# The order of the projection jobs in a fused cross-attention: K jobs in turns with V and Q jobs

## The chip, the cores and the metric

One NeuronCore of one Trainium2 chip runs the whole program. The metric is the device time of one execution in microseconds. The engines named here are TensorE (PE in the profile, its weight loads PEld), VectorE (DVE), ScalarE (ACT), GpSimd (POOL) and the SyncE queue (SP) that issues the DMAs. Each engine works through its own instructions in order and waits on semaphores that the others raise.

## What is computed

Four layers over x of 32 batches x 100 tokens x 256, with a context of 32 x 361 x 192. Each layer adds its result to x.

```
x = x + xattn0(layernorm(x), context)        # 16 heads of 64
x = x + moe(layernorm(x))                    # 8 experts, the best 2
x = x + xattn1(layernorm(x), context, mask)  # has a second layernorm with gamma, beta
x = x + ffn(layernorm(x))                    # fake-quantised

# cross attention, per batch:
q = heads(x @ Wq); k = heads(context @ Wk); v = heads(context @ Wv)
attn = softmax(q k^T / 8)                    # 16 x 100 x 361
out  = (attn v) @ Wo + bo
```

The change is in the function that both attention layers use. The second call differs in that it has a mask (which is added while the maximum is taken) and the second layernorm.

## The kernel before

`attention_phase` (L63) treats the 32 batches one after the other. The body of batch b has 16 half steps (s = 0 to 15). In an even half step TensorE makes the scores of heads s and s+1 (L688), and the product with V of the pair four heads back (L715); in an odd one it transposes the probabilities of two heads (L697). VectorE takes the maxima in even half steps (`row_max`, L524 or L527) and in odd ones copies the transposed probabilities out of PSUM (`evac_pt`, L538) and inverts the row sums (`invert`, L532). ScalarE does both exps in the even half steps (L432). GpSimd multiplies the probabilities by the inverted sums (`normalise`, L326). In the first attention the next pair's scores wait for these exps, since the exps read the scores from PSUM; in the second they wait for the maxima only, since the masked scores are copied to SBUF.

Between these, each body projects the batch after it: 16 jobs, one in each half step, in the order of the list `JOBS`: eight K jobs (5 matmuls of 128x361 each, L648 to L652), two Q jobs (24 matmuls of 128x100, L659 to L661), six V jobs (5 matmuls of 128x512, L667 to L671). Two slots come on top: the transposition of the normalised x ("xt", L632, half step 4) and the output projection of the batch before ("o", 24 matmuls of 128x256, L728 to L730, half step 5). `step_slots` (L157) says what stands in a half step, and in which order; all engines go by it.

Every slot writes one of two PSUM banks, the ring, in turns: `slot_number` (L166) counts the slots through, and TensorE may begin one when the slot two before it is evacuated (`ring_free`, in `take_slot`, L621). What frees a bank differs. A V job is free when ScalarE has copied it (L420). xt is free when ScalarE has scaled it to SBUF (L404, or two instructions at L401 in the second attention); GpSimd splits it a half step later (`split_xt`, L316). K and Q jobs are kept as a high and a low half in 16 bits: ScalarE writes the high half (L413, L416), then VectorE the low half from the same bank (L508, L512), and only this frees it. "o" is free when VectorE has added the residual (`output_sum`, L546).

The order in the queues is written out by hand. On ScalarE (body, L449) the two exps of an even half step stand in front of that half step's slots; context halves follow in half step 3 (`context_hi`, L378), the copy of the attention output in half steps 2 and 10 (`evac_av`, L435). On VectorE (body, L581) the low halves are taken one half step late (the list `late`): in an odd half step they stand behind the two copies, the inversion and, in half steps 3 and 11, the low half of the attention output (`hidden_lo`, L543). Behind them stand pieces of the next layernorm (half steps 0, 1 and 3; the normalised x `xn` at L486) and in half step 5 the context's low half (L557). SP loads x and context two batches ahead and stores the result of b - 1 when the residual is added. The bodies 3 to 28 run in a hardware loop of two bodies per pass, the others are written out. Before body 0 the 16 jobs of batch 0 run once in the order of `JOBS` (the prologue), on the same ring.

Of the kernel before, what the change touches and what calls it, by code (L numbers as in the profile page):

```python
# [33 lines left out]
HEADS, HEAD = 16, 64  # L34
# [19 lines left out]

T_LAG, AV_LAG = 2, 4
PT_RING = 4
O_STEP, XT_STEP = 5, 4

LN_STEPS = (0, 1, 2, 3)
K_JOBS, Q_JOBS, V_JOBS = 8, 2, 6  # L60


def attention_phase(nc, name, x_in, x_out, ctx_main, ctx_rem, wq, wk_main, wk_rem, wv_main, wv_rem, wo,  # L63
# [5 lines left out]
    with ExitStack() as ctx:  # L69
# [81 lines left out]
        wo_his, wo_ready = sem("wo_his"), sem("wo_ready")  # L151


        JOBS = [("k", j) for j in range(K_JOBS)] + [("q", j) for j in range(Q_JOBS)] + [("v", j) for j in range(V_JOBS)]
        PER_BODY = len(JOBS) + 2

        def step_slots(s, project, output):  # L157

            out = [JOBS[s]] if project else []
            if output and s == O_STEP:  # L160
                out.append(("o", 0))
            if project and s == XT_STEP:
                out.append(("xt", 0))
            return out

        def slot_number(b, slot, kind):  # L166
# [30 lines left out]
        def wait_projected(eng, b, slot):  # L197

            if isinstance(b, int) and b == 0:
                wait_emptied(eng, 0, slot, "prologue")  # L200
            else:
                wait_emptied(eng, b - 1, slot, "first" if isinstance(b, int) and b == 1 else "mid")
# [20 lines left out]
        with nc.Block() as block:  # L223
# [246 lines left out]
            def _(dve):  # L470
# [30 lines left out]
                def job(n, par, slot, kind, b):  # L501

                    what, j = slot
                    bk, used = slot_number(b, slot, kind)
                    at = JOBS.index(slot)
                    dve.wait_ge(hi_done, hi_per_batch * n + at + 1)
                    if what == "k":
                        last = nc.vector.scalar_tensor_tensor(k_lo[:, par, j, :], ring_ps[bk][:, 0:KEYS], K_EVAC,  # L508
                                                              k_hi[:, par, j, :], ALU.mult, ALU.subtract)
                    else:  # L510
                        cols = slice(4 * SEQ * j, 4 * SEQ * (j + 1))
                        last = nc.vector.scalar_tensor_tensor(q_lo[:, par, cols], ring_ps[bk][:, 0:4 * SEQ], Q_EVAC,  # L512
                                                              q_hi[:, par, cols], ALU.mult, ALU.subtract)
                    last.then_inc(ring_free[bk], 1)
# [66 lines left out]
                def body(b, par, half, kind):  # L581
                    late = []
                    for s in range(HEADS):
                        if s % 2 == 0:
                            row_max(b, s)
                        else:
                            for h in (s - 1 - T_LAG, s - T_LAG):
                                if h >= 0:
                                    evac_pt(b, h)
                                elif kind != "first":  # L590
                                    evac_pt(b - 1, HEADS + h)
                            invert(b, s - 1)
                        if s == AV_LAG - 1 and kind != "first":
                            hidden_lo(b - 1, 1)
                        if s == 8 + AV_LAG - 1:
                            hidden_lo(b, 0)
                        for slot in late:
                            if slot[0] in "kq":
                                job(b + 1, 1 - par, slot, kind, b)
                            if slot[0] == "o":  # L600
                                output_sum(b - 1, 1 - par, half if par == 1 else half - 1, kind, b)
                        late = step_slots(s, kind != "last", kind != "first")
                        if kind != "last":
                            if s == 0:
                                layernorm_stats(b + 1, 1 - par, half if par == 0 else half + 1)
                            if s == LN_STEPS[1]:
                                layernorm_apply(b + 1, 1 - par)
                            if s == 5 and kind != "penultimate":
                                context_stack_lo(b + 2, par)
                            if s == LN_STEPS[3] and second_ln:  # L610
                                layernorm_apply2(b + 1)
# [8 lines left out]
            def _(pe):  # L620
# [15 lines left out]
                def job(slot, par, kind, n, b):  # L636

                    what, j = slot
                    bk = take_slot(slot, kind, b)
                    if slot == ("k", 0):  # L640
                        pe.wait_ge(c_los, n + 1)
                        pe.wait_ge(c_ready, n + 1)
                    if slot == ("q", 0):
                        pe.wait_ge(xt_ready, n + 1)
                    if what == "k":
                        cols = slice(P * j, P * (j + 1))
                        out = ring_ps[bk][:, 0:KEYS]
                        nc.tensor.matmul(out, wkv_hi[:, 0, cols], c_hi[:, par, :], start=True, stop=False)  # L648
                        nc.tensor.matmul(out, wkv_hi[:, 0, cols], c_lo[:, par, :], start=False, stop=False)  # L649
                        nc.tensor.matmul(out, wkv_lo[:, 0, cols], c_hi[:, par, :], start=False, stop=False)  # L650
                        nc.tensor.matmul(out, wkv_rem_hi[:, 0, cols], c_stack[:, par, :], start=False, stop=False)  # L651
                        last = nc.tensor.matmul(out, wkv_rem_lo[:, 0, cols], c_stack[:, par, :], start=False, stop=True)  # L652
                    if what == "q":
                        for g in range(4):
                            out = ring_ps[bk][:, SEQ * g:SEQ * (g + 1)]
                            for t in range(2):
                                w = slice(INNER * t + P * (4 * j + g), INNER * t + P * (4 * j + g + 1))
                                xs = slice(SEQ * t, SEQ * (t + 1))
                                nc.tensor.matmul(out, wq_hi[:, w], xt_hi[:, xs], start=(t == 0), stop=False)  # L659
                                nc.tensor.matmul(out, wq_hi[:, w], xt_lo[:, xs], start=False, stop=False)  # L660
                                last = nc.tensor.matmul(out, wq_lo[:, w], xt_hi[:, xs], start=False, stop=(t == 1))  # L661
                    if what == "v":
                        t, c = j // 2, j % 2
                        rows = LAST_KEYS if t == 2 else P
                        keys, cols = slice(P * t, P * t + rows), slice(512 * c, 512 * (c + 1))
                        out = ring_ps[bk][0:rows, :]
                        nc.tensor.matmul(out, c_hi[:, par, keys], wkv_hi[:, 1, cols], start=True, stop=False)  # L667
                        nc.tensor.matmul(out, c_hi[:, par, keys], wkv_lo[:, 1, cols], start=False, stop=False)
                        nc.tensor.matmul(out, c_lo[:, par, keys], wkv_hi[:, 1, cols], start=False, stop=False)
                        nc.tensor.matmul(out, c_stack[:, par, keys], wkv_rem_hi[:, 1, cols], start=False, stop=False)  # L670
                        last = nc.tensor.matmul(out, c_stack[:, par, keys], wkv_rem_lo[:, 1, cols], start=False, stop=True)  # L671
                    last.then_inc(ring_full[bk], 1)

                def scores(b, par, h0):

                    if h0 == 0:
                        wait_projected(pe, b, ("q", Q_JOBS - 1))
                    if not (isinstance(b, int) and b == 0 and h0 == 0):
                        if second_ln:
                            pe.wait_ge(max_done, PAIRS * b + h0 // 2)  # L680
                        else:
                            pe.wait_ge(exp_done, HEADS * b + h0)
                    j = h0 // 2
                    cols = slice(SEQ * j, SEQ * (j + 1))
                    for k, (q, keys) in enumerate(((q_hi, k_hi), (q_hi, k_lo), (q_lo, k_hi))):
                        for r in range(2):
                            rows = slice(HEAD * r, HEAD * (r + 1))
                            last = nc.tensor.matmul(score_ps[0:SEQ, r, 0:KEYS], q[rows, par, cols], keys[rows, par, j, :],  # L688
                                                    start=(k == 0), stop=(k == 2))
                    last.then_inc(score_full, 1)  # L690
# [1341 lines left out]
```

## Time and profile before

| | us |
|---|---|
| median of 3 runs | 3476.72 (3474.73 to 3477.69) |
| the profiled execution | 3479.92 |
| its span | 3477.6 |
| busy in the span: TensorE, VectorE | 2825.9 (81%), 1967.5 (57%) |
| busy: ScalarE, GpSimd | 1595.3 (46%), 1087.7 (31%) |

The profile is one execution. The first attention ends near 1231 us, the second runs from about 2010 to 3280. In the views, a line has the start and the length in us, the engine, the line of the kernel and the operation with its tiles; what stands in brackets is the idle time of that engine just before, and what ended it. The length of a matmul is modelled and overlaps the next one's start, so the distance of starts is what counts. On VectorE and ScalarE too an instruction is started a little before the one ahead of it has ended by its record. `x2` behind a line is the number of instructions that it merges.

### The profile page before, as it was taken

Reading aid. Unit: us, or ns where it says so; the run is one execution under the profiler, and the core shown is the slowest. Engines: PE = TensorE matmul, PEld = TensorE weight load, DVE = VectorE, ACT = ScalarE, POOL = GpSimd, SP = SyncE. Lnnn points to the kernel's source line nnn. Section 1 sums busy time; section 2 is a strip of 40 time slices with the busy share of each in tenths; the row PEclk is TensorE's granted clock in tenths of the full one; section 3 lists DMA queues with packets and bytes.
Section 4 is the critical chain, followed back from the end, with each engine's and each line's share of the span. In section 5 each row is a group of like instructions: output and inputs, shape, how many; then the busy total and the mean of one; then the engine's idle time right before and its main releaser. Section 6 shows DMA issues by size and latency. Waiting matters only on the chain. (4 is left out here: it accounts for less than half of the span.)

```text
span 3477.6 us, 78732 instructions
## 1 busy us (share of the span) xinstructions
PE 2825.9 (81%) x25545; PEld 1843.3 (53%) x25546; DVE 1967.5 (57%) x5006; ACT 1595.3 (46%) x4199; POOL 1087.7 (31%) x1909
## 2 busy tenths in 40 slices
PE   6999899899899821698999859888888888888646
PEld 3665566566566611465666435555556555555422
DVE  4666666666666657322222345666666666666497
ACT  4555455454455422433333344555554554555233
POOL 3333333333333300122222233333333333333212
PEclk9999999999999955799999779999999999999765
DMA  2000000000000053200000420000000000000201
GB/s 73 16 20 13 14 19 13 14 20 13 13 19 15 5 169 110 66 30 26 28 28 29 149 88 15 15 14 19 13 13 15 19 13 13 15 18 9 68 0 38
DMA packets 80236, 111.71 MB, mean 32 GB/s; under 512 B 9066, under 2 KB 66362, under 8 KB 79626
## 3 DMA queue, kind: packets, MB, share of 16 engines
q1 hardware_dynamic: 74666, 95.48, 8.8%
q0 software_dynamic: 5472, 14.95, 1.4%
q8 instruction: 59, 0.97, 0.1%
q14 instruction: 39, 0.32, 0.0%
HBM read 86.54 MB, written 23.86 MB: 32 GB/s over the span
## 5 line engine op out<-in xcount | busy, mean ns | idle before, releaser
L326 POOL TENSOR_SCALAR att_probs<-att_probs,att_rinv 100x361 f32<-100x361 f32 x1024 | 577.1, 576 | 1350.2 <-DVE att_rinv L532 1347.1
L538 DVE COPY att_pt<-att_ptps 128x300 f32<-128x300 f32 x1024 | 433.1, 464 | 335.6 <-PE att_ptps L697 334.6
L432 ACT ACTIVATE att_probs<-att_masked,att_negmax 100x361 f32<-100x361 f32 x512 | 301.5, 590 | 473.0 <-DVE att_negmax L524 470.9
L432 ACT ACTIVATE att_probs<-att_score,att_negmax 100x361 f32<-100x361 f32 x512 | 283.1, 558 | 393.6 <-DVE att_negmax L527 393.6
L524 DVE CUSTOM_DVE_ANT_0 att_masked<-att_score,att_maskb 100x361 f32<-100x361 f32 x512 | 252.7, 532 | 252.1 <-PE att_score L688 249.0
L715 PE MATMUL att_av<-att_pt,att_v 128*64 128x100 f32 (+1 forms) x6144 | 379.1, 258 | 3.0 <-DVE att_pt L538 2.8
L527 DVE TENSOR_REDUCE att_negmax<-att_score 100x2 f32<-100x722 f32 x256 | 231.8, 906 | 227.3 <-PE att_score L688 227.3
L648 PE MATMUL att_ring<-att_c_hi,att_wkv_hi 128*128 128x361 f16 x512 | 170.6, 333 | 230.1 <-DVE att_k_lo L508 204.3
L697 PE MATMUL att_ptps<-att_ident,att_probs 100*128 100x100 f32 x3072 | 353.0, 250 | 3.2 <-POOL att_probs L326 2.6
L715 PEld LDWEIGHTS att_av<-att_pt,att_v 128*64 128x64 f32 (+1 forms) x6144 | 278.6, 137 | 142.6 <-issue 136.6
L697 PEld LDWEIGHTS att_ptps<-att_ident,att_probs 100*128 100x128 f32 x3072 | 310.4, 141 | 54.2 <-POOL att_probs L326 6.2
L413 ACT ACTIVATE att_k_hi<-att_ring 128x361 f16<-128x361 f32 x512 | 236.4, 467 | 194.9 <-PE att_ring L652 192.2
L1387 DVE TENSOR_TENSOR experts_z<-experts_bank,experts_up 128x408 f32<-128x408 f32 x114 | 66.4, 583 | 381.2 <-ACT experts_up L1326 381.2
L508 DVE SCALAR_TENSOR_TENSOR att_k_lo<-att_ring,att_k_hi 128x361 f16<-128x361 f32 x512 | 268.4, 524 | 20.5 <-ACT att_k_hi L413 19.5
L420 ACT ACTIVATE att_v<-att_ring 128x512 f32<-128x512 f32 (+1 forms) x384 | 226.7, 590 | 93.1 <-PE att_ring L671 92.1
L648 PEld LDWEIGHTS att_ring<-att_c_hi,att_wkv_hi 128*128 128x128 f16 x512 | 49.6, 97 | 298.1 <-DVE att_k_lo L508 255.0
L1440 PE MATMUL experts_bank<-moe_w_hi,experts_xt_hi 128*128 x456 | 158.0, 346 | 55.5 <-issue 55.5
L688 PE MATMUL att_score<-att_k_hi,att_q_hi 64*100 64x361 f16 x1024 | 182.7, 354 | 5.9 <-ACT att_probs L432 5.6
L1326 ACT ACTIVATE experts_up<-experts_bank 128x408 f32<-128x408 f32 x114 | 58.2, 510 | 254.0 <-PE experts_bank L1443 254.0
L652 PE MATMUL att_ring<-att_c_stack,att_wkv_rem_lo 128*128 128x361 f16 x512 | 167.4, 327 | 0.0
L651 PE MATMUL att_ring<-att_c_stack,att_wkv_rem_hi 128*128 128x361 f16 x512 | 167.0, 326 | 0.0
L649 PE MATMUL att_ring<-att_c_lo,att_wkv_hi 128*128 128x361 f16 x512 | 167.0, 326 | 0.0
(280 smaller groups left out, 6746.5 us busy)
## 6 DMA issues: line engine op xcount, KB each, us to landing
route_w_stage<-in_moe_w SPq DMA_DIRECT2D x64, 316.0 KB, 3.4
att_c_main<-in_ctx_main SPq DMA_DIRECT2D x64, 180.5 KB, 2.6
att_c_rem<-in_ctx_rem SPq DMA_DIRECT2D x64, 180.5 KB, 2.6
rows<-att_out SPq DMA_DIRECT2D x64, 100.0 KB
sum_y<-moe_y SPq DMA_DIRECT2D x10, 640.0 KB, 9.6
att_x<-in_x SPq DMA_DIRECT2D x32, 100.0 KB
route_x<-rows SPq DMA_DIRECT2D x5, 640.0 KB, 5.6
moe_xn<-route_xn SPq DMA_DIRECT2D x5, 640.0 KB, 3.8
```

The source lines that it names most:

```text
L326: nc.gpsimd.tensor_scalar(probs[:, h % 4, 0:KEYS], probs[:, h % 4, 0:KEYS], rinv[:, h:h + 1], 1.0, ALU.mult, ALU.mult).then_inc(norm_done, 1)
L413: nc.scalar.activation(k_hi[:, par, j, :], ring_ps[bk][:, 0:KEYS], ACT.Copy, scale=K_EVAC).then_inc(hi_done, 1)
L420: last = nc.scalar.activation(v_sb[0:rows, par, t, 512 * c:512 * (c + 1)], ring_ps[bk][0:rows, :], ACT.Copy, scale=V_EVAC)
L432: nc.scalar.activation(probs[:, h % 4, 0:KEYS], src, ACT.Exp, scale=sign, bias=negmax[:, h:h + 1], accum_out=rowsum[:, h:h + 1]).then_inc( ...
L508: last = nc.vector.scalar_tensor_tensor(k_lo[:, par, j, :], ring_ps[bk][:, 0:KEYS], K_EVAC, k_hi[:, par, j, :], ALU.mult, ALU.subtract)
L524: last = nc.vector.tensor_tensor_reduce(masked[:, r, :], score_ps[0:SEQ, r, 0:KEYS], maskb[:, :], -1.0, 3.0e38, ALU.add, ALU.min, negmax[: ...
L527: last = nc.vector.tensor_reduce(negmax[:, h0:h0 + 2], score_ps[0:SEQ, :, 0:KEYS], AX.X, ALU.max, negate=True)
L538: nc.vector.tensor_copy(pt_sb[:, h % PT_RING, :], pt_ps[h % 2][:, 0:KEY_TILES * SEQ]).then_inc(pt_done, 1)
L648: nc.tensor.matmul(out, wkv_hi[:, 0, cols], c_hi[:, par, :], start=True, stop=False)
L688: last = nc.tensor.matmul(score_ps[0:SEQ, r, 0:KEYS], q[rows, par, cols], keys[rows, par, j, :], start=(k == 0), stop=(k == 2))
L697: last = nc.tensor.transpose(pt_ps[h % 2][:, SEQ * t:SEQ * (t + 1)], probs[:, h % 4, P * t:P * (t + 1)], ident[0:SEQ, 0:SEQ])
L715: last = nc.tensor.matmul(out, v_sb[0:rows, par, t, HEAD * h:HEAD * (h + 1)], pt_sb[0:rows, h % PT_RING, SEQ * t:SEQ * (t + 1)], start=(t ...
```

## The change

The list of jobs now takes a K job and one of V0, V1, V2, V3, Q0, Q1, V4, V5 in turns: K jobs in the even half steps, the others in the odd ones. xt moves from half step 4 to 6, output from 5 to 8; both are even, and both now stand in front of the half step's job rather than behind it. The number that VectorE waits for on `hi_done` follows the new order (`SPLIT_JOBS`). VectorE adds the residual in the half step of the output itself, right behind the maxima, not one half step late. GpSimd's `split_xt` follows xt (half step 7). TensorE waits for K6 ahead of the scores of heads 0 and 1 and for K7 ahead of those of heads 14 and 15; the wait on the last Q job remains. The prologue goes by the same list. Nothing else is changed, and all banks, tiles, instructions and DMAs are as before.

```diff
--- before.py
+++ after.py
@@ -54,7 +54,7 @@
 
 T_LAG, AV_LAG = 2, 4
 PT_RING = 4
-O_STEP, XT_STEP = 5, 4
+O_STEP, XT_STEP = 8, 6
 
 LN_STEPS = (0, 1, 2, 3)
 K_JOBS, Q_JOBS, V_JOBS = 8, 2, 6
@@ -151,16 +151,20 @@
         wo_his, wo_ready = sem("wo_his"), sem("wo_ready")
 
 
-        JOBS = [("k", j) for j in range(K_JOBS)] + [("q", j) for j in range(Q_JOBS)] + [("v", j) for j in range(V_JOBS)]
+        OTHERS = [("v", 0), ("v", 1), ("v", 2), ("v", 3), ("q", 0), ("q", 1), ("v", 4), ("v", 5)]
+        JOBS = [job for j in range(K_JOBS) for job in (("k", j), OTHERS[j])]
+        SPLIT_JOBS = [job for job in JOBS if job[0] != "v"]
         PER_BODY = len(JOBS) + 2
 
         def step_slots(s, project, output):
 
-            out = [JOBS[s]] if project else []
+            out = []
             if output and s == O_STEP:
                 out.append(("o", 0))
             if project and s == XT_STEP:
                 out.append(("xt", 0))
+            if project:
+                out.append(JOBS[s])
             return out
 
         def slot_number(b, slot, kind):
@@ -502,7 +506,7 @@
 
                     what, j = slot
                     bk, used = slot_number(b, slot, kind)
-                    at = JOBS.index(slot)
+                    at = SPLIT_JOBS.index(slot)
                     dve.wait_ge(hi_done, hi_per_batch * n + at + 1)
                     if what == "k":
                         last = nc.vector.scalar_tensor_tensor(k_lo[:, par, j, :], ring_ps[bk][:, 0:KEYS], K_EVAC,
@@ -581,8 +585,11 @@
                 def body(b, par, half, kind):
                     late = []
                     for s in range(HEADS):
+                        now = step_slots(s, kind != "last", kind != "first")
                         if s % 2 == 0:
                             row_max(b, s)
+                            if ("o", 0) in now:
+                                output_sum(b - 1, 1 - par, half if par == 1 else half - 1, kind, b)
                         else:
                             for h in (s - 1 - T_LAG, s - T_LAG):
                                 if h >= 0:
@@ -597,9 +604,7 @@
                         for slot in late:
                             if slot[0] in "kq":
                                 job(b + 1, 1 - par, slot, kind, b)
-                            if slot[0] == "o":
-                                output_sum(b - 1, 1 - par, half if par == 1 else half - 1, kind, b)
-                        late = step_slots(s, kind != "last", kind != "first")
+                        late = now
                         if kind != "last":
                             if s == 0:
                                 layernorm_stats(b + 1, 1 - par, half if par == 0 else half + 1)
@@ -637,7 +642,7 @@
 
                     what, j = slot
                     bk = take_slot(slot, kind, b)
-                    if slot == ("k", 0):
+                    if slot == JOBS[0]:
                         pe.wait_ge(c_los, n + 1)
                         pe.wait_ge(c_ready, n + 1)
                     if slot == ("q", 0):
@@ -675,6 +680,9 @@
 
                     if h0 == 0:
                         wait_projected(pe, b, ("q", Q_JOBS - 1))
+                        wait_projected(pe, b, ("k", K_JOBS - 2))
+                    if h0 == HEADS - 2:
+                        wait_projected(pe, b, ("k", K_JOBS - 1))
                     if not (isinstance(b, int) and b == 0 and h0 == 0):
                         if second_ln:
                             pe.wait_ge(max_done, PAIRS * b + h0 // 2)
```

## Rows read from the trace of the kernel before

**Rows 1.** Stretches: bounds, length, busy PE, PEld, DVE, ACT, POOL, clock, DMA
```profile
85.00:1180.00 1095.00, 993.90 (x9850) 659.56 (x9848) 675.39 (x1438) 552.72 (x1556) 392.08 (x702) 0.98 0.05 15
2135.00:3205.00 1070.00, 944.58 (x9384) 627.62 (x9382) 665.14 (x2122) 549.95 (x1510) 399.94 (x727) 0.99 0.05 15
```

**Rows 2.** TensorE's waits, 100 to 1180, then 2250 to 3200: total, times, longest
```profile
PE att_ring L648 <- DVE att_k_lo L508: 89.7, 110, 1.3
PE att_ring L632 <- DVE att_k_lo L508: 9.0, 29, 0.3
PE att_ring L648 <- DVE att_k_lo L508: 92.2, 100, 1.3
PE att_ring L632 <- DVE att_k_lo L508: 20.0, 25, 0.8
```

**Rows 3.** Order of time, first layernorm instruction of a body: start, length
```profile
152.80 0.42 DVE L480 BATCH_NORM_STATS2 att_stats<-att_x 100x6 f32<-100x256 f32 x1
...
189.74 0.42 DVE L480 BATCH_NORM_STATS2 att_stats<-att_x 100x6 f32<-100x256 f32 x1
...
1127.43 0.42 DVE L480 BATCH_NORM_STATS2 att_stats<-att_x 100x6 f32<-100x256 f32 x1
...
2210.97 0.42 DVE L480 BATCH_NORM_STATS2 att_stats<-att_x 100x6 f32<-100x256 f32 x1
...
3168.75 0.42 DVE L480 BATCH_NORM_STATS2 att_stats<-att_x 100x6 f32<-100x256 f32 x1
```

**Rows 4.** Stretch behind K5's wait, columns as in rows 1
```profile
613.10:616.00 2.90, 2.90 (x12) 1.78 (x13) 0.67 (x1) 0.47 (x1) 2.00 (x4) 0.51 0.00 0
```

**Rows 5.** Order of time, one body of the first attention: start, length
```profile
600.24 0.35 PE L688 MATMUL att_score<-att_k_hi,att_q_hi 64*100 64x361 f16 x2
...
601.51 0.33 PE L648 MATMUL att_ring<-att_c_hi,att_wkv_hi 128*128 128x361 f16 x1
...
602.28 0.68 PE L697 MATMUL att_ptps<-att_ident,att_probs 100*128 100x100 f32 x6
...
603.66 0.36 PE L688 MATMUL att_score<-att_k_hi,att_q_hi 64*100 64x361 f16 x2
...
603.96 1.12 POOL L326 TENSOR_SCALAR att_probs<-att_probs,att_rinv 100x361 f32<-100x361 f32 x2 [0.36 <-DVE att_rinv L532]
...
604.10 1.59 DVE L486 TENSOR_SCALAR att_xn<-att_x,att_mv,att_rstd 100x256 f32<-100x256 f32 x1
...
605.61 0.89 DVE L527 TENSOR_REDUCE att_negmax<-att_score 100x2 f32<-100x722 f32 x1
...
607.87 0.36 PE L688 MATMUL att_score<-att_k_hi,att_q_hi 64*100 64x361 f16 x2
...
608.59 0.57 DVE L543 SCALAR_TENSOR_TENSOR att_ot_lo<-att_av,att_ot_hi 128x400 f16<-128x400 f32 x1 [0.59 <-ACT att_ot_hi L438]
...
609.09 0.53 DVE L508 SCALAR_TENSOR_TENSOR att_k_lo<-att_ring,att_k_hi 128x361 f16<-128x361 f32 x1
...
609.67 0.33 PE L648 MATMUL att_ring<-att_c_hi,att_wkv_hi 128*128 128x361 f16 x1 [0.47 <-DVE att_k_lo L508]
```

**Rows 6.** Order of time, bodies of the second attention
```profile
2604.09 0.74 ACT L401 ACTIVATE att_xt<-att_ring,att_gbs 128x100 f32<-128x100 f32 x2
...
2627.09 0.36 PE L688 MATMUL att_score<-att_k_hi,att_q_hi 64*100 64x361 f16 x2
...
2631.16 0.36 PE L688 MATMUL att_score<-att_k_hi,att_q_hi 64*100 64x361 f16 x2
...
2634.58 0.36 PE L688 MATMUL att_score<-att_k_hi,att_q_hi 64*100 64x361 f16 x2
...
2640.29 0.53 DVE L508 SCALAR_TENSOR_TENSOR att_k_lo<-att_ring,att_k_hi 128x361 f16<-128x361 f32 x1
```

**Rows 7.** Order of time, a body before the first attention's loop
```profile
119.16 1.19 POOL L326 TENSOR_SCALAR att_probs<-att_probs,att_rinv 100x361 f32<-100x361 f32 x2 [0.38 <-DVE att_rinv L532]
...
119.41 0.51 DVE L486 TENSOR_SCALAR att_xn<-att_x,att_mv,att_rstd 100x256 f32<-100x256 f32 x1
```

## The prediction

> **What bounds the kernel now.** I read the stretches first: in both attention phases TensorE is busy 91% and 88% of the time at a granted clock of 0.98 and 0.99, VectorE 62%, ScalarE 50%, GpSimd 36% [rows 1]. So TensorE sets the pace, and what can be won is its idle time and its half-speed time. The waits of TensorE come second: all its matmul waits are for the low half of a projected K (`k_lo`, L508), in front of a K job (L648) and in front of the x transposition (L632): 98.7 us in 29 bodies, 3.4 per body, in the first attention, 112.2 us in 25 bodies, 4.5 per body, in the second [rows 2]. A body (one batch) lasts 36.9 us where the clock stays up; over the loop's 26 bodies of the first attention the mean is (1127.43 - 152.80)/26 = 37.5, over 25 of the second (3168.75 - 2210.97)/25 = 38.3 [rows 3]. The difference from 36.9 is clock: behind the longest K wait TensorE runs 2.9 us at 0.51 of the clock, the 1.2 GHz level [rows 4]; that costs half of 2.9, 1.5 us, and 10 bodies of the first phase would make 10 x 1.5/26 = 0.6 per body, which is the difference. In the second I take a quarter of the bodies, 0.4.
>
> So TensorE's own work is at least 36.9 - 3.4 = 33.5 per body; a wait also costs some 0.08 of restart around what the view books (five waits: 0.4). I take **33.1** as the work with the waits gone, and with the clock up. That is the end of the range on the good side: (37.5 - 33.1) x 26 + (38.3 - 33.1) x 30 and some 10 us for the four bodies outside the loop = 114 + 156 + 10 = 280 us less.
>
> **What changes.** No instruction is added or removed: the same 5 matmuls per K or V job, the same evacuations, the same DMAs from SP. 18 ring slots per body as before, so the banks alternate as before, with K and V/Q in turns. The eight K jobs stood in eight successive half steps, each needing ScalarE and VectorE before its bank was free two slots later. Now two half steps lie between K jobs, and the slot between them is one that ScalarE alone frees (six V) or that VectorE frees later (two Q). A pair of half steps with two K jobs takes 2634.58 - 2631.16 = 3.42, one with two V jobs 2631.16 - 2627.09 = 4.07 [rows 6]; a K+V pair is the mean, 3.74, so TensorE has 0.3 us more in each pair in which the softmax chain and `k_lo` can go on. The added waits in `scores` (K6 at pair 0, K7 at pair 14) are for jobs of the body before, two half steps old or more: nothing, unless `k_lo` of K7 were a whole body late.
>
> **What is late next, first attention.** I walk the new order with the durations of one old body, t = 0 at its first scores (600.24) [rows 5].
> 1. Pair 0: K0 starts at 1.27, its transposes at 2.04, scores 2 at 3.42 before; with V0 for K1 at 3.74. The VectorE chain behind it is untouched by what TensorE does: `xn` starts at 3.86 and holds VectorE to 5.37, the maximum then starts at 5.37, and scores 4 is released by exp 2.26 later, at 7.63, as before. Due at 3.74 x 2 = 7.48: 0.15 late (this wait is in the old body too). So half steps 0 to 3 take the same time as before, with two V jobs done in place of two K jobs.
> 2. K2 needs the bank of K1, whose `k_lo` stands on VectorE behind the hidden split (L543), which waits for ScalarE: L543 at 8.35, `k_lo` at 8.85, K released 0.58 later, at 9.43 [rows 5]. Due at 7.63 + 1.27 = 8.90. **0.5 of the wait stays.**
> 3. The maximum of pair 4 starts near 9.3, after that `k_lo`; ScalarE is through with both exps 2.1 later (an estimate just inside the 2.26 of step 1), at 11.4, K2's `k_lo` starts 0.5 after that, then the context split (L557, 0.6), so the maximum of pair 6 starts near 13.0 and its exps leave ScalarE at 15.1. Only then does ScalarE evacuate xt (L404), which now stands in half step 6, behind exp 6 and 7; xt is out near 15.5. V3 takes xt's bank. TensorE gets there at scores 6 (11.93) + 1.27 + xt 0.2 + K3 0.77 + transposes 0.52 = 14.7 (0.52 is what is left of a K+K pair of 3.42; xt, two transposes for their six, estimated from it). **A new wait of 0.8.** Before, this wait lay under K5's 1.27.
> 4. Output in half step 8: needs K3's `k_lo`, out 16.6, due near 18. No wait. Its 24 matmuls (2.6 us) give VectorE and ScalarE time to catch up. VectorE waits for it in `output_sum` behind the maximum of pair 8; what stands behind that (two copies of transposed probs) needs transposes that TensorE does 0.8 us (K4) later, so nobody is late. K4 to K7, Q and V4, V5 are due 0.2 to 1 us behind their banks: nothing, say 0.1.
> Sum: 33.1 + 0.15 + 0.5 + 0.8 + 0.1 is 34.7; counted forward, eight pairs of 3.74, output and xt 2.9 and the waits make 34.4. I take **34.5**, without clock falls, because no two waits now stand within 3 us of each other as the xt and K5 waits did. (37.5 - 34.5) x 26 = 78, and four bodies at the ends with 2 us each, 8: **86 us**.
>
> The one term here that could go either way is `xn`. In the old body it took 1.59 us, starting 0.14 after GpSimd's normalisation [rows 5]; in a body before the loop 0.51, starting 0.25 after it [rows 7]. The new order leaves the instructions ahead of both as they were, so I keep 1.59. The Trainium skill (SBUF — State Buffer, "Who interferes with whom") says that VectorE in a two-port mode and GpSimd take the shared port pair as a whole and that the one that issues first keeps the other out; the trace agrees (1.59 = GpSimd's 1.1 and then some 0.5). By that rule a shift of 0.1 us in the order would take 1.08 away; that is a rival below.
>
> **Second attention.** Same walk, t = 0 at 2631.16. `xn` is short here, but two more statistics follow. `k_lo` of K1 starts at 2640.29, t = 9.13 [rows 6], K2 is released at 9.71; due at 7.48 + 1.27 = 8.75. **1.0 stays.** The maximum of pair 4 is at 9.9, exp leaves ScalarE at 12.2, `k_lo` of K2 12.7, context split 13.1 to 13.7, the maximum of pair 6 13.7, exp 14.8, out of ScalarE at 16.0. The xt evacuation takes 0.74 here [rows 6], so V3 is released at 16.85; due at scores 6 (9.71 - 1.27 + 3.74 = 12.2) + 2.76 = 14.95. **1.9 new.** Behind output, K6 (hidden split in half step 11) and V4 (behind Q1) 0.2 and 0.1. Together 3.2 against 4.5 + 0.4 before: 33.1 + 3.2 = 36.3, counted forward 35.9; I take **36.0** and leave the clock falls at 0.4, since a wait of 1.9 in one piece is much like the 0.8 + 1.3 of before. (38.3 - 36.4) x 30 = **57 us**.
>
> Unknown from both sides: V3's wait in the second phase may be 0 (if ScalarE is earlier than I count) to 3.2 (if the context split and the exps slip by another maximum of 1.0 and a split of 0.3): 57 becomes 114 or 18. The K2 waits may be 0 or double: 45 us either way. The prologues: K+V pairs instead of K pairs on the ring, the same work with TensorE near full use in both; 0, between +4 and -4 us.
>
> **Sum.** The profiled execution took 3479.9 us (span 3477.6); 86 + 57 = 143 less gives 3336.8. The median of the runs is 3.2 below the profiled one: **3334 us**.
>
> **Rivals.**
> - *A: nearly all waits go.* The order spaces the K jobs and the other engines catch up. For: VectorE is busy only 62% [rows 1], and the xt wait would need exactly the queue order I assume. Against: steps 2 and 3 rest on queue positions that the trace shows. 3476.7 - 0.85 x 280 = 3239. Chance 0.15.
> - *B: `xn` gets in ahead of GpSimd* in the first attention, 0.51 in place of 1.59. K2's wait goes and the rest starts earlier: about 1.1 per loop body, 29 us: 3305. The skill's rule above is what it hangs on. Chance 0.13.
> - *C: the clock falls in most bodies of the second attention* behind V3's wait of 1.9: 0.75 of 30 bodies x 1.5 = 34 us, and in half of the first's 26, 20 us: 3334 + 54 = 3388. For: the half-speed stretch of now stands right behind the longest wait, that of K5 [rows 4]. Against: with 2.1 us of waits close together it fell only in a quarter of those bodies. [...] Chance 0.17.
> - *D: slower.* The clock falls twice per body, behind K2's wait and behind V3's: 3.0 us per body. The first attention then stays where it is (34.5 + 3.0 = 37.5), its end bodies lose 4, and the second has 36.0 + 3.0 = 39.0 against 38.3: 21 us more, in all 3501. It decides from about 1.8 falls per body. For it speaks that each wait is followed by K or V matmuls at once; against it that the waits of 0.5 in the old body leave the clock up. Chance 0.04.
> - *E: nothing gained:* ScalarE's exps, not the ring, are what TensorE waits for, 3476. Scores 4 is released by exp at the same time in both orders; but the later pairs have slack. Chance 0.04.
> The forecast itself 0.47.
>
> A measurement of this kernel can tell from no change what is more than about 0.2% (7 us) away. Faster: all but D and E and their neighbours, 0.92; same 0.03; slower 0.05. The range takes in B, C and most of the way to A: 3255 to 3400; it leaves out about half of A, D and E.
>
> **What would show it.** The waits of TensorE in the new profile: a K2 wait for `k_lo` of 0.5 and 1.0; V3 (L667) waiting for ScalarE's xt (L404, L401) 0.8 and 1.9; no wait in front of K5 to K7 or output; body starts 34.5 and 36.0 to 36.4 apart; `xn` at 1.58 in the loop. Wrong it is if TensorE waits for `xt_hi`, for exp in the later pairs, or if the granted clock falls under 0.97.

## The result, and the profile after

The changed kernel takes 3309.71 us (median of 4 runs, 3308.93 to 3314.55) against 3477.07 us of the kernel before (4 runs): a ratio of 0.9523, 95% interval 0.9506 to 0.9539, 167 us less. The forecast was 3334 us, 143 less. The profiled execution took 3308.93 us, its span is 3306.1; its lines stand 4 to 8 higher in the code than before (L508 is L512, L648 is L653, L667 is L672).

The stretches of both attention phases in the kernel after (columns as in rows 1):

```profile
85.00:1100.00 1015.00, 982.32 (x10016) 670.61 (x10014) 692.09 (x1459) 561.78 (x1577) 397.26 (x710) 1.00 0.06 16
2060.00:3040.00 980.00, 906.06 (x9189) 616.00 (x9186) 663.43 (x2076) 534.62 (x1475) 390.43 (x709) 1.00 0.05 16
```

TensorE is busy 97% and 92% where it was 91% and 88% [rows 1], and the clock is up. What it still waits for, from 100 to 1100 us (29 bodies) and from 2150 to 3050 (25 bodies):

```profile
PE att_ring L672 <- ACT att_xt L408: 19.0, 29, 0.7
PE att_ring L653 <- DVE att_k_lo L512: 12.4, 26, 0.5
```

```profile
PE att_ring L672 <- ACT att_xt L405: 44.0, 25, 1.9
PE att_ring L653 <- DVE att_k_lo L512: 22.9, 25, 0.9
```

That is two waits per body in place of five [rows 2]: K2 for the low half of K1 (0.48 and 0.92 us), and V3 (L672) for xt to be out of its bank (in the loop's bodies 0.70 and 1.76 us). The starts of the first and the last body of the loop, in either attention:

```profile
146.04 0.42 DVE L484 BATCH_NORM_STATS2 att_stats<-att_x 100x6 f32<-100x256 f32 x1
...
1035.50 0.42 DVE L484 BATCH_NORM_STATS2 att_stats<-att_x 100x6 f32<-100x256 f32 x1
```

```profile
2073.00 0.42 DVE L484 BATCH_NORM_STATS2 att_stats<-att_x 100x6 f32<-100x256 f32 x1
...
3007.01 0.42 DVE L484 BATCH_NORM_STATS2 att_stats<-att_x 100x6 f32<-100x256 f32 x1
```

26 bodies each: 34.2 and 35.9 us, against 37.5 and 38.3 [rows 3]. The chain that makes V3 wait, in a body of the second attention in order of time:

```profile
2406.57 0.54 DVE L512 SCALAR_TENSOR_TENSOR att_k_lo<-att_ring,att_k_hi 128x361 f16<-128x361 f32 x1 [0.19 <-ACT att_k_hi L417]
...
2407.14 0.56 DVE L561 TENSOR_TENSOR att_c_stack<-att_c_rem,att_c_stack 64x361 f16<-64x361 f32 x1
2407.37 0.39 PE L637 MATMUL att_ring<-att_ident,att_xn 100*128 100x100 f32 x2
...
2407.73 0.54 DVE L528 CUSTOM_DVE_ANT_0 att_masked<-att_score,att_maskb 100x361 f32<-100x361 f32 x1
...
2408.37 0.68 PE L705 MATMUL att_ptps<-att_ident,att_probs 100*128 100x100 f32 x6
...
2408.84 0.60 ACT L436 ACTIVATE att_probs<-att_masked,att_negmax 100x361 f32<-100x361 f32 x1 [1.82 <-PE att_ptps L705]
...
2410.02 0.74 ACT L405 ACTIVATE att_xt<-att_ring,att_gbs 128x100 f32<-128x100 f32 x2
...
2410.81 0.39 PE L672 MATMUL att_ring<-att_wkv_hi,att_c_hi 128*128 128x512 f16 x1 [1.76 <-ACT att_xt L405]
```

xt is in its bank at about 2407.6. ScalarE has nothing to do for 1.82 us before its exp at 2408.84, yet it takes xt out only at 2410.02, since the order puts xt behind the two exps, and these wait for maxima that VectorE begins after K2's low half and the context split.

Where the time of the two profiled spans went (3477.6 - 3306.1 = 171.5): from the first layernorm instruction of the prologue to that of the last body, 94.4 us less in the first attention (1155.3 to 1060.9) and 70.3 in the second (1188.1 to 1117.7); the stretch between them is 1.2 longer; behind the last of these instructions it is 8.0 less. Most of that last piece is clock. Before, then after:

```profile
3206.00:3281.00 75.00, 62.33 (x588) 41.17 (x586) 41.82 (x136) 30.42 (x87) 21.16 (x39) 0.91 0.02 6
```

```profile
3043.00:3111.00 68.00, 56.73 (x585) 38.73 (x583) 41.78 (x134) 30.87 (x88) 21.73 (x41) 0.99 0.02 6
```

The same work (588 and 585 matmuls) takes 75 us at 0.91 of the clock and 68 us at 0.99; the missing clock is 6.8 us of the one stretch and 0.7 of the other.

### The profile page after: what moved, and what is told of

It reads as the page before. It is cut to its first block and busy times, and to the rows that moved or that the text cites. A ratio compares the mean times of both kernels' runs of the same rounds, so it can differ in the third digit from the quotient of the medians.

```text
span 3306.1 us, 78798 instructions
## 1 busy us (share of the span) xinstructions
PE 2775.1 (84%) x25545; PEld 1844.7 (56%) x25546; DVE 1989.6 (60%) x5006; ACT 1593.7 (48%) x4199; POOL 1087.0 (33%) x1909
## 5 line engine op out<-in xcount | busy, mean ns | idle before, releaser
L330 POOL TENSOR_SCALAR att_probs<-att_probs,att_rinv 100x361 f32<-100x361 f32 x1024 | 595.0, 592 | 1171.5 <-DVE att_rinv L536 1168.4
L705 PEld LDWEIGHTS att_ptps<-att_ident,att_probs 100*128 100x128 f32 x3072 | 320.0, 140 | 41.7 <-POOL att_probs L330 7.0
L512 DVE SCALAR_TENSOR_TENSOR att_k_lo<-att_ring,att_k_hi 128x361 f16<-128x361 f32 x512 | 270.1, 527 | 87.6 <-ACT att_k_hi L417 84.5
L653 PE MATMUL att_ring<-att_c_hi,att_wkv_hi 128*128 128x361 f16 x512 | 167.5, 327 | 66.1 <-DVE att_k_lo L512 38.8
L672 PE MATMUL att_ring<-att_wkv_hi,att_c_hi 128*128 128x512 f16 (+1 forms) x384 | 149.4, 389 | 74.6 <-ACT att_xt L405 54.3
L655 PE MATMUL att_ring<-att_c_hi,att_wkv_lo 128*128 128x361 f16 x512 | 163.5, 319 | 0.0
```

What stands on the lines that cost most here:

```text
L330: nc.gpsimd.tensor_scalar(probs[:, h % 4, 0:KEYS], probs[:, h % 4, 0:KEYS], rinv[:, h:h + 1], 1.0, ALU.mult, ALU.mult).then_inc(norm_done, 1)
L705: last = nc.tensor.transpose(pt_ps[h % 2][:, SEQ * t:SEQ * (t + 1)], probs[:, h % 4, P * t:P * (t + 1)], ident[0:SEQ, 0:SEQ])
```

## The experiments

Each ran on one chip beside the kernel before; us are medians of four executions (two in the last two rows), with the ratio to the kernel before and its 95% interval. The edits are cut to what matters and stand against the changed kernel.

| run | us | ratio |
|---|---|---|
| changed kernel | 3309.7 | 0.9523 (0.9506 to 0.9539) |
| list alone | 3383.8 | 0.9736 (0.9720 to 0.9753) |
| moves alone | 3438.9 | 0.9896 (0.9880 to 0.9913) |
| xt first on ScalarE | 3219.8 | 0.9262 (0.9247 to 0.9278) |
| K low half first on VectorE | 3302.3 | 0.9494 (0.9478 to 0.9510) |
| both | 3182.0 | 0.9156 (0.9140 to 0.9171) |
| xn first | 3288.7 | 0.9460 (0.9445 to 0.9476) |
| all three | 3180.7 | 0.9148 (0.9132 to 0.9163) |
| output in half step 4 | 3284.6 | 0.9444 (0.9429 to 0.9460) |
| K low half first, K6 longer | 3351.9 | 0.9641 (0.9613 to 0.9669) |
| changed kernel, K6 longer | 3344.9 | 0.9621 (0.9593 to 0.9649) |

**The two halves of the change, each alone**

```diff
-O_STEP, XT_STEP = 8, 6
+O_STEP, XT_STEP = 5, 4
...
-            out = []
+            out = [JOBS[s]] if project else []
...
-            if project:
-                out.append(JOBS[s])
```

With this the job stands in front of xt and output again, and `output_sum` is back one half step behind output, as in the kernel before; the list is the new one.

> The alternating job list alone, with xt in half step 4 and output in half step 5, both behind the job, as in the kernel before. Theory (the ring waits set the gain): V2 now takes K2's bank with only xt between them, and waits for K2's low half, some 1.6 us per body in the first attention and 2.1 in the second; K3 and V3 need nothing. Body 35.2 in the first and 36.0 in the second attention, against 34.2 and 35.9 of the changed kernel: 3335 us, and up to 3375 if the clock falls behind V2's wait. Rival (only the spacing of the K jobs matters, the place of xt and output does not): 3310, as the changed kernel.

Measured 3383.8 us, above the range. The waits are in the predicted places; these are two of one body of the second attention:

```profile
2444.46 0.33 PE L650 MATMUL att_ring<-att_c_hi,att_wkv_hi 128*128 128x361 f16 x1 [0.92 <-DVE att_k_lo L510]
2447.99 0.61 PE L669 MATMUL att_ring<-att_wkv_hi,att_c_hi 128*128 128x512 f16 x1 [1.90 <-DVE att_k_lo L510]
```

V2 (L669) waits 1.90 us for K2's low half, and its first matmul is booked with 0.61 us in place of the 0.39 of the row above from the changed kernel; those behind it start 0.43 us apart, in the kernels at full clock 0.22: half speed, the 1.2 GHz level. I call that a fall of the clock. Bodies are 34.9 us in the first attention (35.1 with the three in which the clock fell), near the 35.2 counted, and 37.6 in the second, where 36.0 was counted: the clock fell in all 26 of its loop bodies. What a fall costs can be read where bodies with and without one stand side by side: 1.4 to 1.7 us, mostly 1.5. So the place of xt and output is worth 74 us on top of the list, about half of it clock (26 x 1.5 = 39). The alternation alone brings 91.

```diff
-        JOBS = [job for j in range(K_JOBS) for job in (("k", j), OTHERS[j])]
+        JOBS = [("k", j) for j in range(K_JOBS)] + [("q", j) for j in range(Q_JOBS)] + [("v", j) for j in range(V_JOBS)]
...
-                        wait_projected(pe, b, ("k", K_JOBS - 2))
-                    if h0 == HEADS - 2:
-                        wait_projected(pe, b, ("k", K_JOBS - 1))
```

> xt and output moved to half steps 6 and 8, in front of the job, with the old list (eight K jobs first). Theory: the K jobs keep their waits, K3 and K4 with 0.5 each, and K7 now waits for xt's evacuation behind the exps: 3440 to 3500 us, no gain to speak of. Rival (the gain comes from output standing where it covers a later chain): 3330 to 3400.

Measured 3438.9 us, 36 us under the kernel before and just past the good end of the theory's range; the rival is out. TensorE's waits from 100 to 1050 us:

```profile
PE att_ring L653 <- DVE att_k_lo L512: 60.4, 76, 1.5
PE att_ring L664 <- DVE att_k_lo L512: 26.1, 26, 1.1
```

86.5 us in 26 bodies, 3.3 each, hardly less than before [rows 2], now up to the Q job (L664). The theory had one place wrong: K7 does not wait for xt's evacuation. K6 waits for K5's low half (1.33 us in a body of the first attention), and the first Q job for K7's (1.0). Most of what is gained here is clock: it fell in no loop body of the first attention (10 before) and in one of the second (6 before in 26), some 24 of the 36 us. The two halves do not add up: alone they bring 91 and 36 us, together 167.

**xt first on ScalarE.**

```diff
                     for s in range(HEADS):
+                        if kind != "last" and s == XT_STEP:
+                            evac_xt(b + 1, kind, b)
                         if s % 2 == 0:
                             exp(b, s)
                             exp(b, s + 1)
                         for slot in step_slots(s, kind != "last", kind != "first"):
-                            if slot[0] == "xt":
-                                evac_xt(b + 1, kind, b)
-                            elif slot[0] != "o":
+                            if slot[0] not in ("xt", "o"):
```

> The changed kernel with one thing moved on ScalarE: in half step 6 it evacuates xt ahead of the two exps. Theory (V3 waits for xt only because xt's evacuation stands behind exps that wait for late maxima): V3's wait goes whole, 0.66 us x 26 and 1.76 us x 30, about 70 us: 3239 us, with bodies of 33.6 and 34.1. Rival (the chain of maxima and exps is itself what the following scores wait for, and V3's wait only hides that): under 20 us, 3290 to 3310, with waits of the scores for maxima or exps in V3's place.

Measured 3219.8 us, 90 less than the changed kernel. Bodies are 33.3 and 33.9 us. The only matmul wait from 2150 to 2900 us is K2's:

```profile
PE att_ring L653 <- DVE att_k_lo L512: 21.0, 23, 0.9
```

V3's wait is gone whole, and no wait of the scores takes its place: the rival is out. The theory's 70 us came short, in the main because a wait that the view books as 0.70 or 1.76 took 0.88 or 1.94 us from the body. The transposes in front of V3 and V3 itself, here without a wait:

```profile
2428.30 0.68 PE L705 MATMUL att_ptps<-att_ident,att_probs 100*128 100x100 f32 x6
...
2428.82 0.38 PE L672 MATMUL att_ring<-att_wkv_hi,att_c_hi 128*128 128x512 f16 x1
```

V3 starts 0.52 us behind them, though they are booked with 0.68. In the changed kernel it is 2.44 (2408.37 to 2410.81 above), 1.92 more, of which 0.16 lie inside the modelled 0.68 and are not counted as idle.

**K low half first on VectorE.**

```diff
+                        for slot in late:
+                            if slot[0] in "kq":
+                                job(b + 1, 1 - par, slot, kind, b)
                         if s == AV_LAG - 1 and kind != "first":
                             hidden_lo(b - 1, 1)
                         if s == 8 + AV_LAG - 1:
                             hidden_lo(b, 0)
-                        for slot in late:
-                            if slot[0] in "kq":
-                                job(b + 1, 1 - par, slot, kind, b)
```

> The changed kernel with one thing moved on VectorE: in half steps 3 and 11 the low half of K1 and K5 stands ahead of the low half of the attention output. Theory: K2's wait goes (0.43 and 0.92 us), but the maximum of pair 6 comes only 0.4 us earlier, since it hangs on ScalarE's exps, and V3's wait for xt grows by the rest: 0.4 us per body, 22 us: 3288 us. Rival (waits add up and each can be taken away by itself): 0.43 x 26 + 0.92 x 30 = 39 us, 3271 us.

Measured 3302.3 us, 7 less than the changed kernel, a third of what the theory gave. The waits from 2150 to 2900 us and the stretch from 2200 to 2900:

```profile
PE att_ring L672 <- ACT att_xt L405: 39.7, 21, 1.9
PE att_ring L637 <- DVE att_k_lo L512: 5.8, 20, 0.3
...
2200.00:2900.00 700.00, 657.76 (x6510) 444.49 (x6508) 471.64 (x1480) 380.12 (x1049) 278.34 (x506) 0.97 0.06 16
```

The mechanism held: K2's wait is gone, V3's has grown to 1.89, and the bodies with the clock up are 33.8 and 35.2 us, 0.4 and 0.7 shorter. But in 15 of 26 loop bodies of the second attention the clock fell, against one in the changed kernel, which gave back some 14 x 1.5 = 21 us of what the shorter bodies brought. This is rival C of the prediction, in another kernel.

**Both.** These are the two diffs above together.

> The changed kernel with the first two of the three moves (xt ahead of the exps, K1's and K5's low halves first). Theory: with V3's wait gone, taking away K2's wait brings what it could not bring alone: 0.45 us x 26 and 0.9 us x 30, 3220 - 39 = 3181 us, and the clock stays up. Rival (moving the low half costs elsewhere, and the half-speed stretches seen with that move alone belong to it): 3210 us or more, with a granted clock of 0.97 in the second attention.

Measured 3182.0 us. The theory's sum was right to 1 us: taken away behind V3's wait, K2's wait brings 38 us where alone it brought 7. Bodies are 32.8 and 33.15 us, no body fell to the low clock; what is left is 0.3 in front of xt in the second attention:

```profile
PE att_ring L637 <- DVE att_k_lo L512: 6.3, 22, 0.3
...
85.00:1000.00 915.00, 914.01 (x9382) 628.47 (x9382) 651.00 (x1370) 528.91 (x1480) 374.85 (x669) 1.00 0.06 18
```

TensorE is busy 914 of 915 us. This gives the number that the prediction estimated as 33.1, its work with no wait: 32.8 us per body in the first attention.

**xn first,** in the first attention only.

```diff
+                        if kind != "last" and s == LN_STEPS[1] and not second_ln:
+                            layernorm_apply(b + 1, 1 - par)
                         for slot in late:
...
-                            if s == LN_STEPS[1]:
+                            if s == LN_STEPS[1] and second_ln:
                                 layernorm_apply(b + 1, 1 - par)
```

> The changed kernel; in the first attention only, VectorE normalises x (xn, L486 before) ahead of K0's low half in half step 1, so it is issued before GpSimd's normalisation starts, not 0.14 us after. Theory (two engines share a port, the first keeps the other out): xn falls from 1.58 to about 0.5 us, and the bodies of the loop go from 34.2 to 33.1 us, which is what the bodies outside the loop, with a short xn, have: 1.1 x 26 = 29 us, 3281 us. Rival (xn is long in the loop for another reason, as a register wait there): xn stays 1.58, the body stays 34.2, 3310 us.

Measured 3288.7 us. VectorE's xn and the GpSimd instruction beside it:

```profile
516.03 0.41 DVE L490 TENSOR_SCALAR att_xn<-att_x,att_mv,att_rstd 100x256 f32<-100x256 f32 x1
...
516.27 1.16 POOL L330 TENSOR_SCALAR att_probs<-att_probs,att_rinv 100x361 f32<-100x361 f32 x2 [0.27 <-DVE att_rinv L536]
```

Started 0.24 us ahead of GpSimd in place of 0.14 behind it [rows 5], xn takes 0.41 us, in all bodies of the loop. The rival is out: the loop alone does not make xn long. The bodies of the loop are 33.4 us, not 33.1: V3 still waits 0.5. 0.8 x 26 is the 21 us. That the order against GpSimd decides is shown; that a shared port is the reason is not, since no view shows a port. The Trainium skill (SBUF — State Buffer, "Who interferes with whom") says that VectorE in a two-port mode and GpSimd cannot use their shared pair of ports at once, and that the one that issues first keeps the other out. The trace agrees here (0.41 ahead of GpSimd, 1.58 behind it), but not with the recorded start taken as the moment of issue: in the body of [rows 7] xn starts 0.25 behind GpSimd and takes 0.51.

**All three.**

> The changed kernel with all three moves: xt evacuated ahead of the exps on ScalarE, K1's and K5's low halves ahead of the attention output's on VectorE, xn ahead of K0's low half in the first attention. Theory: no wait of TensorE for a bank is left, bodies of 32.7 and 33.1 us, 3177 us. Rival (the softmax chain is next): bodies stay above 33.3 and 33.9 with waits of the scores for maxima or exps, 3215 us.

Measured 3180.7 us, beside 3182.0 for two of them: the intervals overlap, so xn first adds nothing that can be told. Bodies are 32.7 against 32.8 in the first attention. With xt and K low half first the long xn was already hidden. This version and the one before it are the fastest here, 295 us under the kernel before and 129 under the changed one.

**Output in half step 4.**

```diff
-O_STEP, XT_STEP = 8, 6
+O_STEP, XT_STEP = 4, 6
```

> The changed kernel with output in half step 4 in place of 8 (in front of K2). Its 2.6 us of matmuls then stand between K2's bank wait and V3's. Theory (V3 waits for a chain that starts with the scores of pair 6, so cover ahead of those takes off only what had made that chain late): output takes over K2's wait for K1's low half, 0.5 and 0.9 us, V3's wait falls from 0.66 to 0.4 and from 1.76 to 1.2: 3281 us. Rival 1 (any cover ahead of half step 7 shortens V3's wait by its length): V3's wait is gone, 3240 us. Rival 2: output's place does not matter, 3310 us.

Measured 3284.6 us against 3281 of the theory; both rivals are out by 25 to 45 us. The waits from 2150 to 2900 us:

```profile
PE att_ring L672 <- ACT att_xt L405: 24.1, 22, 1.1
PE att_ring L736 <- DVE att_k_lo L512: 20.9, 21, 1.0
```

Output (L736) has K2's wait, and V3's is 1.1 in place of 1.76. The 2.6 us of matmuls in front covered 0.65 of it.

**When the clock falls.** "K low half first" and the changed kernel each get four more 128x361 matmuls per body in K6, far from the waits; their results are overwritten.

```diff
+                        for again in range(4 if j == 6 else 0):
+                            nc.tensor.matmul(out, wkv_hi[:, 0, cols], c_hi[:, par, :], start=True, stop=True)
                         nc.tensor.matmul(out, wkv_hi[:, 0, cols], c_hi[:, par, :], start=True, stop=False)
```

> The variant with K1's and K5's low halves first (bodies of 35.2 us in the second attention, 36.8 in every other one, where the clock fell), with four more matmuls of 128x361 in job K6, whose results are overwritten: 0.62 us of TensorE work far behind V3's wait of 1.9 us. Theory (whether the clock falls behind a wait depends on where in time it lies, so on the length of the bodies): the bodies become 35.8 us and the falls go or become rare, 3300 us or less. Rival (it depends on the waits around it, the 0.3 us in front of xt and the 1.9 in front of V3): half of the bodies fall as before, 3302 + 56 x 0.62 = 3337 us.

> The changed kernel with the same four matmuls in K6 of each body: bodies of 34.8 and 36.5 us. Theory (length and position): V3's wait of 1.76 us is the same, and the clock may now fall in a good part of the bodies of the second attention where before it fell in one or two: 3310 + 35 us without, 3365 us with half of them. Rival (the waits alone): one or two falls, 3345 us.

Measured 3351.9 and 3344.9 us. For the first of them both theory and rival are wrong: the falls did not go and did not stay at half, they rose to 23 of 26 loop bodies of the second attention. The second came out as its rival said, with 3 falls. The stretch 2200 to 2900 us of K low half first with K6 longer, then of the changed kernel with K6 longer:

```profile
2200.00:2900.00 700.00, 658.10 (x6389) 440.72 (x6387) 451.19 (x1424) 366.79 (x1011) 267.24 (x485) 0.96 0.05 16
...
2200.00:2900.00 700.00, 647.61 (x6517) 439.00 (x6514) 464.00 (x1460) 376.08 (x1038) 277.12 (x504) 1.00 0.05 16
```

The bodies of the loop in the profiled executions, one execution of each kernel, 26 bodies each. First the second attention, then two rows of the first:

| kernel | longest wait and the one ahead, us | body without a fall | falls |
|---|---|---|---|
| before | 0.8; 0.9 later 1.3 | 37.9 | 6 |
| moves alone | 0.2; 2.5 later 1.4 | 37.8 | 1 |
| changed | 0.9; 5.4 later 1.8 | 35.9 | 1 |
| xn first (same code there) | 0.9; 5.4 later 1.8 | 35.9 | 4 |
| changed, K6 longer | 0.9; 5.4 later 1.8 | 36.3 | 3 |
| output in half step 4 | 1.0; 8.0 later 1.1 | 35.3 | 0 |
| K low half first | 0.3; 1.7 later 1.9 | 35.2 | 15 |
| K low half first, K6 longer | 0.3; 1.7 later 1.9 | 35.8 | 23 |
| list alone | 0.9; 1.6 later 1.9 | not seen (37.6) | 26 |
| before, first attention | 0.3; 0.9 later 1.3 | 36.9 | 10 |
| list alone, first attention | 0.5; 1.6 later 1.4 | 34.9 | 3 |

"0.9; 5.4 later 1.8" is a wait of 0.9 us, and one of 1.8 that begins 5.4 us after the first has ended; the longest wait is the second of the two. A wait of 1.8 us with nothing close ahead seldom brings the clock down; one of 1.9 with a second one close ahead does so in most bodies. Whether the near wait does it or the 0.1 us more is not separated: no run has 1.9 us alone. A near pair is not enough either, by the last row and by the first.

Which bodies fall is regular. In the second attention they are 4, 9, 14, 19, 23 and 28 before, and 11, 18 and 25 in the changed kernel with K6 longer, all with the same waits as the bodies between them. So in equal bodies the moment in time decides, and the count depends on the length of the body and the start of the phase as well as on the waits. That fits the counts for one and the same pair of waits (1 to 4, and 15 against 23). What rule gives the count stays open.

## Why the prediction was right

The direction, the places and the sizes of the waits came out as walked; the sum was 24 us short of the gain. By the two profiled spans it is 28: 8 in the first attention, 13 in the second, 8 behind it, less 1 between them. Four of these go back, since the forecast took the median 3.2 us below the profiled execution, and the median of the new kernel is 0.8 above its own. Point by point:

- *TensorE sets the pace, its `k_lo` waits are the time to be won.* Right. Its work without waits was taken as 33.1 us per body; the run with both moves showed 32.8 in the first attention. The 33.1 contained 0.08 us of restart for each wait, which no run shows; V3's wait took 0.18 more from the body than is booked (0.88 for 0.70, 1.94 for 1.76).
- *Half steps 0 to 3 as before, K2 keeps a wait of 0.5 and 1.0.* Measured 0.48 and 0.92.
- *A new wait of V3 for xt behind the exps, 0.8 and 1.9.* Measured 0.70 and 1.76; its cause is shown by the run with xt first, where it is gone whole.
- *No wait for output, K4 to K7, V4, V5.* Right: the view has only two lines per phase. VectorE does stand behind output in `output_sum`, 2.3 us per body (57.5 us in 25 bodies):

```profile
DVE att_out L556 <- PE att_ring L738: 57.5, 25, 3.5
```

  and TensorE waits for nothing that is queued behind it, as argued.
- *First attention 34.5 per body, 86 us.* Measured 34.2, and 94 us: 85 in the loop's 26 bodies (78 forecast), 9 at the ends (8 forecast). Counting forward (34.4) was nearer than adding waits to 33.1; the term that was mis-sized is that floor. No loop body fell to the low clock, as forecast; but the reason given, that no two waits stand close together, is not shown to be the one.
- *Second attention 36.0 + 0.4, 57 us.* Measured 35.9 with the one fall in it, and 70 us. The term that failed is the 0.4 us per body for clock falls, 12 us in all: one fall in 26 loop bodies was left, 0.06 per body. I had reasoned that 1.9 us in one piece is like 0.8 + 1.3. Here it was not (1 fall against 6), for a reason that the table above leaves open.
- The last 8 us are for the most part a clock term that the sum did not have: the end of the second attention ran at 0.91 of the clock before and at 0.99 after.
- *Rival B* (xn ahead of GpSimd) did not happen by itself, as expected: 1.58 us in all 26 loop bodies. When forced, it brought 21 us where 29 were given. *Rival C* (falls behind V3's wait) did not happen here, but does with the low half moved (15 of 26); with the same waits the count still went from 1 to 4, so how often the clock falls is in part an accident of timing. *Rival A* (nearly all waits go, 3239) was off the path for a reason that could be removed: with two moves in two queues the time is 3182.

## What to carry to other kernels

Where two banks alternate between jobs, count for each job which engines free its bank and what stands in front of that in their queues. Spacing the jobs that need two engines brought 91 us, and the place of the two odd slots 74 more, much of it clock; one evacuation moved ahead of two exps, on an engine that was idle at that moment, brought 90, as much as the new list by itself. Waits on one chain do not add: the same move brought 7 us while a longer wait stood behind it and 38 us once that was gone, so take the last wait of a chain first. And count the falls of the clock in every version: shorter bodies can lose on it what they win.

## What the runs showed of the hardware that I had not expected

- The clock fell seldom behind a wait of 1.8 us with none close ahead (1 to 4 of 26 bodies) and mostly behind one of 1.9 with one of 0.3 to 0.9 close ahead (15 to 26 of 26), but only in 3 to 10 of 26 behind 1.3 or 1.4 with one of 0.3 to 0.8 close ahead. It cost 1.4 to 1.7 us each time. Equal bodies fall at regular distances (before, every fourth or fifth of the second attention), and the same code had 1 and 4 falls when only the phase ahead of it was shorter.
- VectorE's normalisation of 100x256 takes 1.58 us when GpSimd starts 0.14 ahead of it, and 0.41 when it starts 0.24 ahead of GpSimd. But in a body before the loop, with GpSimd 0.25 ahead, it took 0.51 [rows 7]: which of the two is recorded first does not decide alone.
- A wait of TensorE for a bank took about 0.2 us more from the body than the idle time that the view books (0.88 for 0.70, 1.94 for 1.76). Of this, 0.16 is the modelled end of the matmuls ahead, which lies behind the point at which the next one starts when nothing holds it.
